# Attention pipeline one pair of blocks deeper, with the router weighting on GpSimd

## The chip, the core and the metric

The kernel runs on one core of a Trainium2 chip. The metric is the device time of one execution in microseconds, the median of several. The engines named below are TensorE (PE), VectorE (DVE), ScalarE (ACT), GpSimd (POOL) and the DMA queues that SyncE and GpSimd feed. Each engine works through its own instructions in order and waits on semaphores for the others.

## The reference

A transformer layer over 16 batches of 512 tokens of width 128. Three parts matter here:

- Routed linear attention. Each token goes to two of eight experts. Rows are sorted by expert; per block of 128 rows k and v are products with the expert's weights, q is shared. q and k are each the product of two small linear maps. Attention is linear, eight heads of 16:

```
attn = einsum('bihd,bjhd->bhij', q, k) * causal
intra = einsum('bhij,bjhe->bihe', attn, v)
inter = einsum('bihd,bhde->bihe', q, state)
state = state + einsum('bjhd,bjhe->bhde', k, v)
```

- The combination per token: `out = sum over the two choices of (row * router weight)`, then each head is divided by its root mean square, projected with `o_w`, scaled and added to x.
- The feed-forward entry: layer norm, modulation, `silu(h w1 + b1) * (h w2 + b2)` behind one linear map, and router logits for a mixture of eight experts, four chosen. The mixture itself follows and is not part of the change.

## The kernel before, in words

Three stages run one after the other: preparation and routing (to about 178 us), the attention block (178 to 907 us), the mixture of experts (to the end). The change is in the attention block, plus the place of some weights and constants.

The attention block works on 160 blocks of 128 rows, 40 for every four batches, two at a time: 80 pairs, numbered g. Every engine has the same loop over g written out (`for g in ITERATIONS`), and what it does for which pair in which order is fixed there. Index n is a block, n = 2g and 2g+1. For a pair:

- `turn` (line 966) transposes the loaded rows into bank 0; ScalarE's `keep_turned` (843) copies them to `turned`.
- `keys_values(n)` (978) is one product 128x128 by 384 columns into bank 1: k through its first map, k through its second map, v. ScalarE copies the first third to `k1s` (850) and the last to `vx` (855), VectorE multiplies the second third with `k1s` to `kf` (1136). The next `keys_values` may overwrite bank 1 only after `kf`.
- `turn_k` (985) transposes `kf` into bank 0, and `split_heads` (864) copies it twice, even and odd heads, to `kx`.
- `scores` (995) fills the wide four banks; VectorE's `mask_scores` (1142) masks them to `att`, one instruction of 128x1024 per block.
- `mask_k` (871), `states` (1016, k times v), VectorE's `sum_state` (1154, `su`), and GpSimd's `sum_masked` (756, `sm`) carry the state; `mask_q` (1162) makes `qm`; `carried` (1027) and `attend` (1035) write the outputs into bank 2, which are copied, turned back (1046), copied and stored.

Beside the pairs run the posts, the work per batch once its rows are stored. There are two slots per pair, slot = 2g and 2g+1. `at(step, slot)` says which batch has its step in this slot: step + J1[b], where J1[b] = J1[0] + 10 b (PERIOD = 10), and J1[0] is 42 + GATHER = 58 before. So one batch takes ten slots, five pairs. Steps of a batch: eight gathers on GpSimd (765) at -16 to -9; weighting by the router weight on ScalarE (893, eight instructions) at -8; sum of the two choices on GpSimd (778); squares on ScalarE (900); sums over a head on VectorE (1196); `invert`, ten dependent short steps that give the inverse root (1179 to 1187) for the heads of batch b and the layer norm of batch b-1, the last of which gives `offset` (1210); the normalising product (1216). From step 0 all of it goes through bank 3: turned heads, `jt` (904), projection, `jm` (908), turned again, `x_all` (1223) and the norm's statistics, `js` (915), the turning of `js`, `jh` (921), first linear map, two products (1058) with their ScalarE passes, `hq` (1237), router products (1102), and the copy of the logits (1244). `states` also uses bank 3, so before it TensorE waits (`emptied`) until the last post has been read out.

After pair 79 the loop goes on with posts alone until LAST = J1[15] + 18, slot 226. `choose` picks the feed-forward experts for the first ten batches at four of the late slots. SyncE stores the outputs of pair g-1 and loads rows six pairs ahead, in one queue.

Of the kernel before, what the change touches and what calls it, by code (L numbers as in the profile page):

```python
# [14 lines left out]
P = 128  # L15
D = 128
# [36 lines left out]
def adaln_block(nc, x, gate_wT, q_w, k_w, v_wT, fmT, norm_c, o_wT, lin0, lin0_b, s1w1, s1b1, s1w2, s1b2, fgateT,  # L53
                ew1, ew3, ew2, shw1, shw3, shw2, lin1, lin1_b, s2w1, s2b1, s2w2, s2b2, cT, wmod, out):
    ctx = ExitStack()
    with ctx:
# [26 lines left out]
        sel127 = sb("sel127", [P, P])  # L83
        reach = sb("reach", [P, 2, P])
        column = sb("column", [P, P])
        slot = sb("slot", [P, NBK])
        first = sb("first", [P, NBK])
        steps128 = sb("steps128", [P, NT * max(SUPER)])
        before = sb("before", [P, E, E])
        tri = sb("tri", [P, P], BF16)  # L90
        ones = sb("ones", [P, P], BF16)
# [31 lines left out]
        zero = ph.enter_context(nc.sbuf_tensor("zero", [P, 1, ZW], F32))  # L123
        stats = ph.enter_context(nc.sbuf_tensor("stats", [P, TILES, 6], F32))
# [116 lines left out]
        with nc.Block() as block:  # L241
            @block.sync
            def _(sp):
# [22 lines left out]
                for dst, src in ((oT[:, :], o_wT), (gF[:, :], fgateT), (kvv[:, :, 2 * P:3 * P], v_wT.rearrange("e c k -> c e k")),  # L266
# [79 lines left out]
            def _(act):  # L346
# [6 lines left out]
                for e in range(E):  # L353
                    act.wait_ge(s_fold, 2 + e)
                    act.activation(kvv[:, e, 0:P], bank[e % 4][:, 0:P], ACT.Copy)
                    act.activation(kvv[:, e, P:2 * P], bank[e % 4][:, P:2 * P], ACT.Copy).then_inc(s_wcopy, 1)
# [286 lines left out]
        turned = tb("turned", [P, 2, 2, 2, P])  # L643
        k1s = tb("k1s", [P, 2, P])
        kf = tb("kf", [P, 2, P])
        km = tb("km", [P, 2, P])
        kx = tb("kx", [P, 2, 2 * P])
        vx = tb("vx", [P, 4, 4, 4 * DK])
# [3 lines left out]
        sm = tb("sm", [P, 4, P])  # L652
# [7 lines left out]
        s_k1 = sem("k1_copied")  # L660
        s_ve = sem("values_copied")
# [20 lines left out]
        gst = tb("gst", [P, 2, NT * TOPA, D])  # L682
# [12 lines left out]
        s_g = [sem("rows_gathered0"), sem("rows_gathered1")]  # L695
# [11 lines left out]
        s_ne = sem("norm_variance")  # L707
# [14 lines left out]
        h_all = hq[:, :, D:ROW]  # L722


        PERIOD, GATHER = 10, 16
# [6 lines left out]
        CHOICES = [J1[9] + 17 + 2 * k for k in range(TOPF)]  # L732
# [11 lines left out]
        ITERATIONS = range(-2, LAST // 2 + 1)  # L744
# [4 lines left out]
        with nc.Block() as block:  # L749
            @block.gpsimd  # L750
            def _(pool):
                def sum_masked(n):
                    pool.wait_ge(s_su, n + 1)
                    if n >= 3:
                        pool.wait_ge(s_o, (n - 3) // 2 + 1)
                    pool.tensor_tensor(sm[:, n % 4, :], su[:, n % 4, :], headm[:, :], ALU.mult).then_inc(s_sm, 1)  # L756

                def gather(b, k):
                    u, s = b % 2, sum(b >= x for x in B0[1:])
                    if k == 0:  # L760
                        for i in range(2):
                            pool.wait_ge(s_os[i], 16 * ((C0[s + 1] // 2 + 1 - i) // 2))
                        if b >= 2:
                            pool.wait_ge(s_onT, b - 1)
                    pool.indirect_dma_start(gst[:, u, k, :], None, orow[s],  # L765
                                            bass.IndirectOffsetOnAxis(idxs[:, b * NT + k // TOPA, k % TOPA:k % TOPA + 1], 0),
                                            bounds_check=BLOCKS[s] * P - 1, oob_is_err=False).then_inc(s_g[u], 16)

                def post(slot):
# [4 lines left out]
                    b = at(-7, slot)  # L774
                    if b is not None:
                        gv = gst[:, b % 2, :, :].rearrange("p (i s) d -> p i s d", s=TOPA)
                        pool.wait_ge(s_gw, b + 1)
                        pool.tensor_tensor(gv[:, :, 0, :], gv[:, :, 0, :], gv[:, :, 1, :], ALU.add).then_inc(s_gs, 1)

# [3 lines left out]
                def scatters(slot):  # L783

                    for s in range(1, NS):
                        lo, hi = NT * TOPA * B0[s], NT * TOPA * B0[s + 1]
                        begin, end = C0[s - 1] - 4, C0[s] - 10
# [17 lines left out]
            def _(sp):  # L805
# [22 lines left out]
                for g in range(-2, PAIRS + 1):  # L828
                    if here(g - 1):
                        store(g - 1)  # L830
                    if 4 <= g + 6 < PAIRS:
                        load(g + 6)
# [4 lines left out]
            def _(act):  # L837
                def keep_turned(g):
                    act.wait_ge(s_t, g + 1)
                    if g >= 2:  # L840
                        act.wait_ge(s_s, g - 1)
# [762 lines left out]
```

## Time and profile before

| what | value |
|---|---|
| median of 3 runs | 1362.42 us (1359.58 to 1362.49) |
| profiled execution | 1364.42 us |
| its span | 1362.7 us |
| busy: PE, DVE, ACT, POOL | 80%, 65%, 50%, 43% |
| granted TensorE clock, mean | 0.895 |

The span runs from the first to the last instruction; the execution's own time is a little longer. Busy shares are means over stages with different limits, so they say little on the attention block alone. In the lines of the timeline the first number is the start in us, the second how long the line's instructions took together; what stands in brackets is how long the engine had been idle and what released it. "L1142" is line 1142 of the kernel. Matmuls overlap, so from one start to the next is the better measure for TensorE.

### The profile page before, as it was taken

The page shows a single profiled execution, that of the slowest core. Times are in us where ns is not written, and L with a number is a line of the kernel's source. Part 1 is how long each engine was busy: PE and PEld are TensorE (multiplying, and loading weights), DVE is VectorE, ACT ScalarE, POOL GpSimd, SP SyncE. Part 2 cuts the span into 40 slices and gives each one's busy share as a digit, 9 for nine tenths or more (in the row PEclk, how much of TensorE's full clock was granted, in tenths as well). Part 3 has the DMA queues.
Part 4 walks back from the last instruction along what each step waited for, and adds up shares of the span by engine and source line. Part 5 has one row for each costly group of instructions (what it writes and reads, how often), then busy time and mean ns, then how long its engine had stood idle before and what let it go on. Part 6 is the DMA issues. An engine that isn't in the chain of part 4 may idle for free. (4 is left out here: it accounts for less than half of the span.)

```text
span 1362.7 us, 27085 instructions
## 1 busy us (share of the span) xinstructions
PE 1093.7 (80%) x9330; PEld 781.4 (57%) x9330; DVE 879.8 (65%) x1823; ACT 683.2 (50%) x1653; POOL 589.9 (43%) x626
## 2 busy tenths in 40 slices
PE   2891159999888889988989856643999999999997
PEld 2571136666666666666666522312777776777774
DVE  5448856666677677877777673343666666666663
ACT  1461035555566666666666533321555555555553
POOL 2002724434766466543343354131555545455451
PEclk8895569999999999999999855556999999999997
DMA  9940223323433233322221110004233243242220
GB/s 315 375 173 32 92 81 111 95 83 99 119 97 97 75 104 101 93 78 67 60 73 45 36 31 24 8 0 114 79 97 112 70 122 87 70 139 70 82 66 15
DMA packets 83535, 125.71 MB, mean 92 GB/s; under 512 B 9040, under 2 KB 65872, under 8 KB 79312
## 3 DMA queue, kind: packets, MB, share of 16 engines
q1 hardware_dynamic: 73168, 98.86, 24.1%
q0 software_dynamic: 10240, 25.18, 5.7%
q8 instruction: 76, 1.25, 0.4%
q14 instruction: 51, 0.42, 0.1%
HBM read 71.32 MB, written 52.69 MB: 91 GB/s over the span
## 5 line engine op out<-in xcount | busy, mean ns | idle before, releaser
L1142 DVE SCALAR_TENSOR_TENSOR att<-reach,endrel,wide 128x1024 f32<-128x1024 f32 x160 | 204.4, 1277 | 139.2 <-PE wide L995 138.8
L1437 POOL TENSOR_TENSOR eg<-eg,hq 128x512 f32<-128x512 f32 x128 | 173.2, 1359 | 210.9 <-ACT eg L1532 182.8
L1561 DVE TENSOR_TENSOR epp<-ep,epp 128x512 fp32r<-128x512 f32 x160 | 149.2, 932 | 131.1 <-ACT epp L1537 129.6
L199 POOL DMA_INDIRECT routed_rows<-hq,idxs x128 | 135.5, 1059 | 155.3 <-DVEq L611 114.8
L756 POOL TENSOR_TENSOR sm<-su,headm 128x128 f32<-128x128 f32 x160 | 76.0, 475 | 234.1 <-DVE su L1154 232.3
L1481 PE MATMUL bank<-epp,w2p 128*128 128x512 f32 x480 | 156.7, 435 | 2.9 <-DVE epp L1561 2.9
L1537 ACT ACTIVATE epp<-ep 128x512 fp32r<-128x512 f32 x160 | 100.8, 630 | 105.4 <-DVE ep L1568 105.4
L978 PE MATMUL bank<-kvw,turned 128*128 x320 | 148.2, 545 | 4.7 <-ACT turned L843 3.5
L765 POOL DMA_INDIRECT gst<-attended_rows,idxs x128 | 133.9, 1046 | 33.6 <-issue 32.3
L850 ACT ACTIVATE k1s<-bank 128x128 f32<-128x128 f32 x160 | 44.3, 277 | 159.5 <-PE bank L978 159.5
L1481 PEld LDWEIGHTS bank<-epp,w2p 128*128 128x128 f32 x480 | 89.7, 190 | 40.2 <-issue 20.8
L1471 PE MATMUL bank<-hp,w1p 128*128 128x512 f32 x321 | 92.9, 398 | 9.7 <-DVE ep L1568 5.8
L995 PE MATMUL wide<-turned,kx 32*128 32x128 f32 x2560 | 95.4, 286 | 3.6 <-ACT kx L864 3.6
L864 ACT ACTIVATE kx<-bank,parity 128x256 f32<-128x256 f32 x160 | 66.7, 468 | 60.0 <-PE bank L985 59.9
L995 PEld LDWEIGHTS wide<-turned,kx 32*128 32x128 f32 x2560 | 80.1, 189 | 20.1 <-ACT kx L864 18.9
L1471 PE MATMUL wide<-hp,w3p 128*128 128x512 f32 x318 | 89.7, 390 | 0.0
L1035 PE MATMUL bank<-att,vx 128*32 128x128 f32 x2560 | 87.6, 278 | 0.0
L1532 ACT ACTIVATE eg<-bank 128x512 f32<-128x512 f32 x107 | 62.8, 586 | 30.4 <-PE wide L1471 15.4
L1471 PEld LDWEIGHTS bank<-hp,w1p 128*128 128x128 f32 x321 | 61.5, 192 | 24.0 <-DVE ep L1568 6.2
L1035 PEld LDWEIGHTS bank<-att,vx 128*32 128x32 f32 x2560 | 65.8, 110 | 11.3 <-issue 5.1
L1568 DVE TENSOR_TENSOR ep<-wide,eg 128x512 f32<-128x512 f32 x106 | 72.2, 681 | 0.0
L1471 PEld LDWEIGHTS wide<-hp,w3p 128*128 128x128 f32 x318 | 59.9, 188 | 12.9
(269 smaller groups left out, 2133.8 us busy)
## 6 DMA issues: line engine op xcount, KB each, us to landing
hq<-weight_rows SPq DMA_DIRECT2D x16, 2048.0 KB, 9.7
routed_rows<-zero SPq DMA_DIRECT2D x4, 5120.0 KB, 24.5
rows<-routed_rows SPq DMA_DIRECT2D x80, 256.0 KB, 2.9
attended_rows<-ob SPq DMA_DIRECT2D x80, 128.0 KB
out<-fin SPq DMA_DIRECT2D x16, 256.0 KB, 2.4
routed_rows<-hq,idxs POOLq DMA_INDIRECT x128, 2.4
gst<-attended_rows,idxs POOLq DMA_INDIRECT x128
kw_raw<-in_k_w SPq DMA_DIRECT2D x1, 512.0 KB, 5.2
```

Source lines behind the costliest of these rows:

```text
L199: pool.indirect_dma_start(hs[s], bass.IndirectOffsetOnAxis(idxs[:, t, k:k + 1], 0), hq[:, t, :], None, bounds_check=BLOCKS[s] * P - 1, oob ...
L756: pool.tensor_tensor(sm[:, n % 4, :], su[:, n % 4, :], headm[:, :], ALU.mult).then_inc(s_sm, 1)
L765: pool.indirect_dma_start(gst[:, u, k, :], None, orow[s], bass.IndirectOffsetOnAxis(idxs[:, b * NT + k // TOPA, k % TOPA:k % TOPA + 1], 0) ...
L978: pe.matmul(bank[1][:, 0:KV], turned[:, n // 2 % 2, 0, n % 2, :], kvw[:, bass.ds(w, KV)], start=True, stop=True).then_inc(s_kv, 1)
L995: mm = pe.matmul(wide[:, p, (2 * a + par) * P:(2 * a + par + 1) * P], kx[r, par, a * P:(a + 1) * P], turned[r, g % 2, 1, a, :], start=True ...
L1035: mm = pe.matmul(bank[2][32 * p:32 * p + 32, n % 2 * P:(n % 2 + 1) * P], vx[:, n % 4, p, par * DK:(par + 2) * DK], att[:, n % 2, p, par * ...
L1142: dve.scalar_tensor_tensor(out=att[:, n % 2, :, :], in0=reach[:, :, :].rearrange("p a c -> p (a c)").unsqueeze(1) .to_broadcast([P, 4, 2 * ...
L1437: pool.tensor_tensor(g, g, rows_of(b % 2, n, n + 1), ALU.mult).then_inc(s_eu, 1)
L1471: mm = pe.matmul(ps[:, :], w[:, wk, n, :], hp[:, b % 2, hk, :], start=(wk + hk == 0), stop=(hk == 1))
L1481: mm = pe.matmul(bank[0][:, :], w2p[:, wk, n, :], epp[:, k % RING, hk, :], start=(n + wk + hk == 0), stop=(n == NU - 1 and hk == 1))
L1537: act.activation(epp[:, (k - 1) % RING, 0, :], ep[:, (k - 1) % RING, :], ACT.Copy).then_inc(s_eh, 1)
L1561: dve.tensor_tensor(epp[:, (k - 1) % RING, 1, :], ep[:, (k - 1) % RING, :], epp[:, (k - 1) % RING, 0, :], ALU.subtract).then_inc(s_el, 1)
```

## The change

- Products run two pairs ahead of the scores (`keys_values(2g+4)`), turned rows three ahead, `turn_k` and `states` one ahead. Rings grow with it: `turned` 3, `kf` and `km` 4, `sm` 6, `gst` 3.
- The 384 columns of the product are ordered k1, v, k2, and one ScalarE copy `keep_products` takes k1 and v together into `kvx`, in place of two. `kf` takes k1 from there.
- `states` goes into the first 256 columns of bank 1 instead of bank 3, so `emptied` on TensorE goes away; bank 3 belongs to the posts. `states(g+1)` waits for the `kf` of the pair two ahead.
- The weighting moves from ScalarE to GpSimd as two instructions of 128x512; the normalising product moves from VectorE to GpSimd as one.
- GATHER is 24, so J1[0] is 66 and LAST 234: all posts come eight slots later. The steps are spread anew (squares at -12, sums at -9, inverse steps 1 to 3, 4 and 5, 6 to 10 at -5, -4, -3; `js` at 8 and its turning at 9), the statistics of the norm use semaphores in place of `drain`, the four choices stand at slots 173, 175, 183, 185, and the loop starts at -3.
- Constants of the routing stage move into memory that is freed. GpSimd's `sum_masked` stands behind both slots' posts and scatters.

```diff
-        PERIOD, GATHER = 10, 16
+        PERIOD, GATHER = 10, 24
...
+                def weigh(b, k):
+                    part = gathered(b)[:, :, k, :]
+                    w = wslot[:, b * NT:(b + 1) * NT, k:k + 1].to_broadcast([P, NT, D])
+                    pool.tensor_tensor(part, part, w, ALU.mult).then_inc(s_gw, 1)
...
                 for g in ITERATIONS:          # GpSimd
                     for i in range(2):
                         post(2 * g + i)
-                        if here(g):
-                            sum_masked(2 * g + i)
                         scatters(2 * g + i)
+                    if here(g + 1):
+                        sum_masked(2 * g + 2)
+                        sum_masked(2 * g + 3)
...
+                def keep_products(n):
+                    act.wait_ge(s_kv, n + 1)
+                    if n >= 6:
+                        act.wait_ge(s_o, (n - 6) // 2 + 1)
+                    act.activation(kvx[:, n % 6, :, :, 0:DK],
+                                   bank[1][:, 0:2 * P].rearrange("q (m h d) -> q m h d", m=2, d=DK),
                                    ACT.Copy).then_inc(s_ve, 1)
...
                 def states(g):
-                    emptied(2 * g - 2)
-                    emptied(2 * g - 1)
+                    pe.wait_ge(s_kf, min(2 * g + 4, NBK))
```

TensorE's order in one round, before and after:

```
before: keys_values(2g+2) turn(g+2) states(g) turn_outputs(g-1) keys_values(2g+3)
        post(2g) post(2g+1) carried(g) turn_k(g+1) attend(g) scores(g+1)
after:  keys_values(2g+4) turn_outputs(g-1) turn_k(g+1) post(2g) keys_values(2g+5)
        turn(g+3) carried(g) states(g+1) post(2g+1) attend(g) scores(g+1)
```

ScalarE's after: `keep_outputs(g-1) keep_products(2g+4) output_rows(g-1) split_heads(g+1) keep_products(2g+5) post(2g) keep_turned(g+3) mask_k(2g+4) mask_k(2g+5) post(2g+1)`.

VectorE's after: `mask_scores(2g) k_features(2g+4) mask_scores(2g+1) k_features(2g+5) emptied(2g) post(2g) sum_state x2 mask_q x2 post(2g+1)`. Here `emptied` holds the addition into `x_all` and the copy of the logits, and `post` the rest:

```diff
-                    b = at(-5, slot, NB + 1)
-                    if b is not None:
-                        invert(b, *((1, 5), (5, 8))[half])
-                    b = at(-4, slot, NB + 1)
-                    if b is not None:
-                        if half == 0:
-                            invert(b, 8, 11)
...
+                    for step, ops in ((-5, (1, 4)), (-4, (4, 6)), (-3, (6, CHAIN + 1))):
+                        b = at(step, slot, NB + 1)
+                        if b is not None:
+                            invert(b, *ops)
+                            if step == -3 and b:
+                                dve.scalar_tensor_tensor(out=offset[:, :], in0=mv[:, :, 0], scalar=-1.0,
```

## Rows read from the trace of the kernel before

**Rows 1.** The head of the page.

```profile
span 1362.7 us, 27085 instructions
```

**Rows 2.** Three windows of the attention block; columns: each engine's busy us (count), PEclk, DMA.

```profile
192.00:414.00 222.00, 197.43 (x2780) 143.19 (x2779) 152.37 (x301) 125.56 (x386) 114.32 (x145) 0.99 0.33 99
414.00:779.00 365.00, 326.47 (x4140) 232.65 (x4140) 268.46 (x606) 233.32 (x671) 172.87 (x216) 0.99 0.26 75
779.00:907.00 128.00, 83.67 (x211) 37.69 (x210) 53.20 (x182) 45.48 (x101) 39.74 (x37) 0.54 0.07 18
```

**Rows 3.** Timeline of one pair without posts.

```profile
199.66 0.91 PE L978 MATMUL bank<-kvw,turned 128*128 x2
199.80 1.28 DVE L1142 SCALAR_TENSOR_TENSOR att<-reach,endrel,wide 128x1024 f32<-128x1024 f32 x1 [1.84 <-PE wide L995]
...
201.15 0.29 DVE L1136 TENSOR_TENSOR kf<-bank,k1s 128x128 f32<-128x128 f32 x1
201.30 0.38 PE L1046 MATMUL bank<-ident,oTs 128*128 128x128 f32 x2
201.50 0.80 DVE L1154 SCALAR_TENSOR_TENSOR su<-su,carry,bank 128x128 f32<-128x128 f32 x2
201.63 0.91 PE L978 MATMUL bank<-kvw,turned 128*128 x2
...
202.40 0.74 PE L1027 MATMUL bank<-qm,sm 128*128 128x128 f32 x4
...
203.60 0.81 DVE L1162 SCALAR_TENSOR_TENSOR qm<-column,erel,turned 128x128 f32<-128x128 f32 x2
203.75 0.33 PE L985 MATMUL bank<-ident,kf 128*128 128x128 f32 x1 [0.50 <-DVE kf L1136]
204.11 0.84 ACT L864 ACTIVATE kx<-bank,parity 128x256 f32<-128x256 f32 x2 [0.80 <-PE bank L985]
205.01 1.17 PE L995 MATMUL wide<-turned,kx 32*128 32x128 f32 x32
206.12 0.91 PE L978 MATMUL bank<-kvw,turned 128*128 x2
```

**Rows 4.** Timeline of a pair with posts.

```profile
509.76 2.44 ACT L893 ACTIVATE gst<-gst,wslot 128x128 f32<-128x128 f32 x8
510.45 0.68 DVE L1223 TENSOR_TENSOR x_all<-bank,x_all 128x512 f32<-128x512 f32 x1
511.28 1.10 PE L1058 MATMUL bank<-jh,mat 128*128 128x512 f32 x2 [1.43 <-DVE x_all L1223]
512.28 1.27 POOL L778 TENSOR_TENSOR gst<-gst 128x512 f32<-128x512 f32 x1 [1.79 <-ACT gst L893]
512.57 1.01 DVE L1232 TENSOR_SCALAR var<-mv 128x4 f32<-128x4 f32 x1
```

**Rows 5.** Timeline of the stretch with posts alone.

```profile
795.10 0.60 ACT L904 ACTIVATE jt<-bank 128x512 f32<-128x512 f32 x1 [1.27 <-PE bank L1051]
...
818.42 0.60 ACT L904 ACTIVATE jt<-bank 128x512 f32<-128x512 f32 x1 [1.27 <-PE bank L1051]
...
832.58 1.88 PE L1102 MATMUL bank<-gF,hq 128*128 128x8 f32 x8 [0.92 <-DVE hq L1237]
832.89 0.20 DVE L1187 SCALAR_TENSOR_TENSOR inv<-tmp,inv 128x36 f32<-128x36 f32 x1
833.12 0.16 DVE L1210 SCALAR_TENSOR_TENSOR offset<-mv,inv 128x4 f32<-128x4 f32 x1
833.32 1.65 ACT L915 ACTIVATE js<-x_all,offset,inv 128x128 f32<-128x128 f32 x4 [3.79 <-DVE offset L1210]
835.02 1.11 PE L1051 MATMUL bank<-ident,js 128*128 128x128 f32 x4 [0.56 <-ACT js L915]
835.06 0.99 POOL L765 DMA_INDIRECT gst<-attended_rows,idxs  x1 [0.30 <-issue]
838.22 0.60 ACT L904 ACTIVATE jt<-bank 128x512 f32<-128x512 f32 x1 [1.27 <-PE bank L1051]
```

More of the change, by code:

```diff
@@ L693, in adaln_block @@
         mv = tb("mv", [P, NT, 2])
-        s_g = [sem("rows_gathered0"), sem("rows_gathered1")]
+        s_g = [sem(f"rows_gathered{i}") for i in range(3)]
         s_gw = sem("rows_weighted")
@@ L976, in keys_values @@
                         pe.wait_ge(s_kf, n)
-                        pe.wait_ge(s_ve, n)
-                    pe.matmul(bank[1][:, 0:KV], turned[:, n // 2 % 2, 0, n % 2, :], kvw[:, bass.ds(w, KV)], start=True,
+                    if n >= 4:
+                        pe.wait_ge(s_su, n // 2 * 2 - 2)
+                    pe.matmul(bank[1][:, 0:KV], turned[:, n // 2 % 3, 0, n % 2, :], kvw[:, bass.ds(w, KV)], start=True,
                               stop=True).then_inc(s_kv, 1)
@@ L1106, in _ @@
                 for g in ITERATIONS:
-                    if here(g + 1):
-                        keys_values(2 * g + 2)
                     if here(g + 2):
-                        turn(g + 2)
-                    if here(g):
-                        states(g)
+                        keys_values(2 * g + 4)
                     if here(g - 1):
@@ L1115, in _ @@
                     if here(g + 1):
-                        keys_values(2 * g + 3)
+                        turn_k(g + 1)
                     post(2 * g)
-                    post(2 * g + 1)
+                    if here(g + 2):
+                        keys_values(2 * g + 5)
+                    if here(g + 3):
+                        turn(g + 3)
                     if here(g):
@@ L1121, in _ @@
                     if here(g + 1):
-                        turn_k(g + 1)
+                        states(g + 1)
+                    post(2 * g + 1)
                     if here(g):
@@ L1219, in post @@
-                    b = at(2, slot)
-                    if b is not None and half == 1:
-                        dve.wait_ge(s_yT, b + 1)
-                        xb = x_all[:, b * NT:(b + 1) * NT, :]
-                        dve.tensor_tensor(xb, bank[3][:, :].rearrange("p (i d) -> p i d", d=D), xb,
-                                          ALU.add).then_inc(s_x2, 1)
                         dve.wait_ge(s_x2, b + 1)
                         for i in range(NT):
-                            dve.bn_stats(bst[:, i, :], x_all[:, b * NT + i, :])
-                        dve.drain()
+                            ins = dve.bn_stats(bst[:, i, :], x_all[:, b * NT + i, :])
@@ L1229, in post @@
+                        ins.then_inc(s_ne, 1)
+                        dve.wait_ge(s_ne, 2 * b + 1)
                         for i in range(NT):
-                            dve.bn_aggr(mv[:, i, :], bst[:, i, :])
-                        dve.drain()
-                        dve.tensor_scalar(var[:, NT * H:NV], mv[:, :, 1], EPS, None, ALU.add).then_inc(s_ne, 1)
-                        dve.wait_ge(s_ne, b + 1)
-                    b = at(15, slot)
-                    if b is not None and half == 1:
+                            ins = dve.bn_aggr(mv[:, i, :], bst[:, i, :])
@@ L1236, in post @@
+                        ins.then_inc(s_ne, 1)
+                    b = at(5 + PERIOD, slot)
+                    if b is not None:
                         dve.wait_ge(s_w2, b + 1)
```

259 lines of the change are left out of this document (126 added, 133 removed).

## The prediction

> **What bounds the kernel now.** I read the page's head first: 1362.7 us of span, 27085 instructions [rows 1]. The profiled execution took 1364.42 us, so 1.7 us lie around the span; the median shown is 1362.42. The sum below is made on that execution, and its difference is put on the median. Next I cut the span where the attention block changes character [rows 2]. From 192 to 414 us (pairs 0 to 32) TensorE is busy 197 of 222 us; from 414 to 779 (pairs 33 to 79, with posts in nearly all) 326 of 365 us; from 779 to 907 there are only posts left, 211 matmul records in 128 us, and the granted clock is 0.54, near the 1.2 GHz level. The router and the experts behind 907 are not touched. So two things count: the time of a pair, and the length of that tail.
>
> Last I read the order of time inside a pair without posts [rows 3]. It lasts 6.46 us (199.66 to 206.12). TensorE's own starts give its parts: first product, turning of rows and states together 1.64, turned outputs 0.33, second product 0.77, so each group of four 128-column matmuls about 0.44; second `turn_k` to scores 1.26, scores 1.11. Without waits that is 5.7. The rest is one wait: the second half of `turn_k` starts at 203.75, 0.50 after TensorE could go on, released by VectorE's `kf`, which stands behind the 1.27 us `att`. In the tail nothing overlaps: all jobs go through bank 3 one after another, one batch per 19.8 us (jt at 818.42 and 838.22) [rows 5].
>
> **The change, part by part.**
>
> *Pair without posts.* The turned k now comes a pair later, so the 0.50 wait at `turn_k` goes. But bank 1 still has one buffer: `keys_values(2g+5)` waits for `kf(2g+4)`. In the trace `kf` starts 1.49 after the first product and takes 0.29 [rows 3]. One copy of 128x256 replaces two of 128x128; I bound it by the `kx` row, 0.42 for one of that size. It would end 1.37 after the product, but VectorE's first `att` ends at 1.41 too, so `kf` still ends near 1.75 and the second product starts at 1.81. Between the two stand only outputs 0.33 and `turn_k` 0.22: a new wait of 0.5. Second product to 2.57, `turn` (held by `split_heads`, 0.84 behind the copy and the output rows, to 2.65) to 3.1, carried to 3.6. `states` waits for `kf(2g+5)`, which the second round trip gives at 3.54: from 3.60, to 4.05; attend to 5.06, scores to 6.16. So 6.16 for 6.46, 0.3 less. Bounds: 5.7 (TensorE alone) and 6.46 (nothing won). For pairs 0 to 32: 33 x 6.16 = 203.3, plus 2.5 for register loads and the first inverse steps, 205.8 against 222.4: -16.6. The 222.4 holds one pair of 8 us at a low clock and the 2.44 us of weighting on ScalarE, which there stood in front of `split_heads` [rows 4].
>
> *Prologue.* Two products more run before the first scores, each a round trip of 1.8 [rows 3], at the low clock a little more: +4.2 (bounds 3.6 and 5).
>
> *Pairs with posts.* Five pairs make one batch. (a) Turned heads, 0.44, hide in the new wait; the projection is 1.10 long, 0.93 to the next start (the products' 0.91 overlap their follower by 0.15 in the same way [rows 3]): 7.1. (b) `lin0` waits for `x_all`, which VectorE starts only behind `kf` at 3.54 and needs 0.68 [rows 4]: 7.4. (c) two products, the first covers the wait and adds 0.43, the second 0.93: 7.5. (d) router products hide in the wait: 6.2. But on VectorE the logits' copy and two inverse steps follow `kf` to 4.2, the sums wait for `states` to 4.25, sums and masks of q take 0.80 and up to 0.81 [rows 3], and then come five more steps of 0.23 and the offset [rows 5]: 7.1, where the next `att` was due at 6.3. (e) So `att` is 0.75 late and the second product starts at 2.56. ScalarE copies it by 3.9, and has Square (estimated at 0.65 from the 0.60 of `jt`) and `js` 1.65 [rows 5] in one slot behind that; TensorE turns `js` in the same pair, where before two slots lay between. The turn waits until 6.15; with 0.44, attend 1.01 and scores 1.11 the pair takes 8.7. Sum 36.9 for five, against 365 us / 47 pairs x 5 = 38.8 [rows 2].
>
> *GpSimd's new work.* It gets two weightings and the normalising product, each like its 1.27 us sum [rows 4]; ScalarE loses 2.44, VectorE one product. GpSimd was busy 172.87 of the 365 us [rows 2], 18.4 for five pairs; three products more (3.8), some 0.3 between its DMA issues [rows 5] and, in the first pairs, up to ten scatters of 1.3 leave it inside 37 us. `sum_masked` stands behind them in its queue, but carried products of the next pair need it 3 us into that pair, so it has that slack. The collision is dearer: with GpSimd's product running, VectorE's 128x4 `var` took 1.01 [rows 4], where a 128x4 `offset` takes 0.16 [rows 5]. In (c) the sums start at 4.68 behind the delayed `states`, `sm` and one gather (0.99 and 0.30 of issue [rows 5]) follow, and by my estimate the second weighting starts about 7.44 and VectorE's third inverse step about 7.48. If it is caught, the next `att` is 1.25 late, (d) takes 7.35 and five pairs 38.2. It is even odds; I take the middle, 37.6. Pairs 33 to 79: the first eight, with few posts since they start eight slots later, 57; the rest 292; together 349 against 364.8: -15.7 (bounds -20.5 and -10).
>
> The Trainium skill, GPSIMD Engine Reference, section Specifications, says that GpSimd's SBUF interfaces are "Shared with VectorE (contention with DVE instructions in a 2-port perf mode or with two SBUF inputs)". The trace agrees for the `var` row; by the rule the masked scores, which read PSUM and one SBUF operand, would be left alone, and the collision would stay confined to inverse steps and masks of q.
>
> *Tail.* The posts come eight slots later, so when the pairs end six batches have their heads still to turn, not five. One more turn of the bank: +19.8. The first four choices of experts cost 23.3 - 19.8 = 3.5 there before (jt 795.10 to 818.42 to 838.22 [rows 5]); spread over two batches they fit in VectorE's idle time: -3.5. The first stretch starts with one product fewer: -0.7 net. Then the order on VectorE. Before, seven inverse steps stood ahead of the wait for the router's products: offset 833.12, `js` 833.32, and the turn at 835.02, 2.44 after the router's start at 832.58. Now steps 4 to 10 stand behind the copy of the logits, which waits for the router's 1.88: 1.92, 0.22 for the copy (estimated from the steps beside it), 7 x 0.23, 0.20 from offset to `js`, 1.65, 0.06: the turn comes 5.66 after the router. That is 3.2 a batch and nothing covers it, since the bank's next user is this turn. Six times beyond the first stretch, 19.3. Sum 19.8 - 3.5 - 0.7 + 19.3 = +34.9 (bounds 31 and 39; 15.6 if the steps cost nothing).
>
> **Sum.** -16.6 + 4.2 - 15.7 + 34.9 = +6.8. Span 1369.5, the median 1369.2.
>
> **The rivals.** *Faster, by the round trip.* Both trips of bank 1 lie on a pair's path. If `kf` is out 1.68 after the product, not 1.81, each of about 50 pairs loses 0.26: -13, and 1356. It decides early: 6.8 us are gone at 0.07 a trip. For it: a copy and a semaphore less. Against: the `att` ahead of `kf` ends at 1.41 whatever ScalarE does. *Break-even:* no collision and VectorE on time in (d): 0.7 and a little for each of 7.4 batches, 1362. For it: the steps are short and `sm` collides rarely. *Collisions:* the weightings catch VectorE in (c) and the choices in the tail: 38.2 for five pairs, +4.6, and 1.3 in each of three tail batches, 1378. *The pipeline gives nothing:* the one buffer of bank 1 sets the pair at 6.46 as before; 10 us less won, 1379.
>
> **How the numbers follow.** Forecast 0.40, faster by the round trip 0.27, break-even 0.15, collisions 0.12, nothing gained 0.06. What a measurement of this kernel can tell from no change is 0.2%, 2.7 us. Faster 0.27, within 0.15, slower 0.58. The range 1353 to 1380 holds all but the ends of the cases, since pairs without posts alone may err by 0.15 x 33 and the tail by 4; the forecast's own is 1364 to 1376.
>
> **What would show it.** `turn_k` without a wait, and a wait of about 0.5 of the second product on `kf`; pairs of 6.16 early; the first `att` near 196; a turn of `js` that waits on ScalarE in pair (e); jt in the tail 23 us apart, six of them, with inverse steps behind the copy of the logits; about 163 us from the last attend to the router block where now it is 128. It is wrong if the tail's batches stay near 20 us, or if five pairs take under 36.

## The result, and the profile after

The changed kernel takes 1400.06 us (median of 8 runs, 1393.23 to 1400.79) against 1362.32 us (8 runs of the kernel before): ratio 1.0267 [1.0248, 1.0286], 2.7% slower. The forecast was 1369 us with a range to 1380. The direction was right, the size was not: +37.7 us where +6.8 were forecast.

The profiled execution took 1402.03 us. The head of its page:

```profile
span 1399.9 us, 26473 instructions
```

The attention block cut as in [rows 2], again pairs 0 to 32, pairs with posts, posts alone (the cuts lie where the block's parts now lie, so each is a little longer or shorter by itself):

```profile
196.60:410.00 213.40, 192.81 (x2771) 145.94 (x2772) 150.17 (x277) 110.47 (x298) 117.44 (x152) 0.99 0.34 104
410.00:784.00 374.00, 330.50 (x4143) 242.03 (x4144) 279.79 (x602) 195.81 (x502) 195.09 (x237) 0.96 0.25 71
784.00:946.00 162.00, 92.95 (x198) 40.85 (x196) 55.55 (x192) 38.34 (x69) 55.61 (x52) 0.52 0.05 14
```

The middle window grew, although VectorE has one operation less per batch and ScalarE eight; its granted clock fell from 0.99 to 0.96. Measured between the same events in both traces (first `att`, `att` of pair 33, first matmul of the last `attend`, the next stage's first ScalarE copy):

| stretch | before | after | difference | forecast |
|---|---|---|---|---|
| to the first `att` | 191.8 | 196.7 | +4.9 | +4.2 |
| pairs 0 to 32 | 222.4 | 213.4 | -9.0 | -16.6 |
| pairs 33 to 79 | 364.8 | 371.9 | +7.1 | -15.7 |
| last attend to the next stage | 128.4 | 163.8 | +35.4 | +34.9 |
| the rest | 455.3 | 454.3 | -1.1 | 0 |

Prologue and tail came as forecast. Of the 30.5 us missed, 22.8 lie in pairs 33 to 79 and 7.6 in pairs 0 to 32, of which pairs 30 and 31 already have posts and took 8.06 and 8.03 us. Five pairs took 38.5 us among pairs 40 to 49 and 41.7 from pair 60 on, where 37.6 were forecast. One kind of pair sticks out: (c), the one in which VectorE has `hq` and the first inverse steps, took 10.64 us late in the block (forecast 7.5) and 8.8 to 8.9 us before. (d), (e), (a) and (b) took 8.33, 7.95, 7.26 and 7.35.

Pair (c) at its longest, in the timeline of the changed kernel:

```profile
667.35 0.74 DVE L1229 SCALAR_TENSOR_TENSOR hq<-bank,bias,js 128x512 f32<-128x512 f32 x1
667.56 1.04 POOL L765 DMA_INDIRECT gst<-attended_rows,idxs  x1 [0.28 <-issue]
...
668.01 1.70 DVE L1236 TENSOR_SCALAR var<-mv 128x4 f32<-128x4 f32 x1
668.62 1.05 POOL L775 TENSOR_TENSOR gst<-gst,wslot 128x512 f32<-128x512 f32 x1
...
669.84 1.04 POOL L765 DMA_INDIRECT gst<-attended_rows,idxs  x1 [0.16 <-issue]
...
670.20 2.04 DVE L1183 SCALAR_TENSOR_TENSOR tmp<-tmp,var 128x36 f32<-128x36 f32 x1
...
670.91 1.27 POOL L793 TENSOR_TENSOR gst<-gst 128x512 f32<-128x512 f32 x1
672.28 1.28 DVE L1143 SCALAR_TENSOR_TENSOR att<-reach,endrel,wide 128x1024 f32<-128x1024 f32 x1
...
673.95 1.64 PE L990 MATMUL bank<-kvw,turned 128*128 x2 [3.03 <-issue]
675.39 1.06 PE L977 MATMUL bank<-ident,rows 128*128 128x128 f32 x4
```

The reader is to see two short VectorE operations that are not short: `var` of 128x4 elements takes 1.70 us and the third inverse step 2.04, where the same operations take 0.15 and 0.20 elsewhere. Each begins inside a gather of GpSimd and ends within 0.06 us of the end of the GpSimd product behind that gather (668.62 + 1.05 = 669.67; 670.91 + 1.27 = 672.18). Such an operation is called held here. The next `att` starts right after, at 672.28, some 3.3 us late; it holds `kf`, that holds bank 1, and TensorE stands for 3.03 us. The second price follows: after that wait the same product takes 1.64 us for 0.91 and the turning 1.06 for 0.60. The granted clock by windows (the column before the last two) shows why:

```profile
661.50:668.80 7.30, 7.30 (x93) 4.87 (x89) 5.79 (x10) 3.79 (x10) 2.16 (x4) 1.00 0.21 56
670.50:673.90 3.40, 0.42 (x4) 0.33 (x3) 3.37 (x4) 0.62 (x2) 1.65 (x2) 0.94 0.21 58
673.90:676.50 2.60, 2.55 (x8) 1.84 (x9) 1.50 (x4) 0.40 (x2) 0.00 (x0) 0.50 0.00 0
```

Full clock while TensorE was busy, then 0.42 us of work in 3.4, then 0.50: the 1.2 GHz level.

Why the pair was 8.9 us before pair 55: GpSimd still had scatters (`routed_rows`) then, and one of them lay between the weighting and the next gather. The changed kernel, pair 50:

```profile
545.33 1.07 POOL L765 DMA_INDIRECT gst<-attended_rows,idxs  x1 [0.31 <-issue]
545.75 1.76 DVE L1236 TENSOR_SCALAR var<-mv 128x4 f32<-128x4 f32 x1
546.42 1.05 POOL L775 TENSOR_TENSOR gst<-gst,wslot 128x512 f32<-128x512 f32 x1
...
547.64 1.03 POOL L199 DMA_INDIRECT routed_rows<-hq,idxs  x1 [0.17 <-issue]
...
548.00 0.20 DVE L1183 SCALAR_TENSOR_TENSOR tmp<-tmp,var 128x36 f32<-128x36 f32 x1
548.23 1.28 DVE L1143 SCALAR_TENSOR_TENSOR att<-reach,endrel,wide 128x1024 f32<-128x1024 f32 x1
```

One long hold, and none in the scatter: the third step starts 0.36 us into it, as far as it does into the gather at 669.84, but no product stands right behind and it takes 0.20. The scatters end and the pair gets 1.8 us longer, so less work on GpSimd made it slower.

Not every VectorE operation on SBUF (the on-chip memory that both engines read) is held. The norm's statistics, `bst`, read SBUF alone and started inside a product 33 times in this trace; each took 0.27 to 0.29 us, as elsewhere:

```profile
659.70 1.09 POOL L775 TENSOR_TENSOR gst<-gst,wslot 128x512 f32<-128x512 f32 x1
659.81 0.86 DVE L1220 BATCH_NORM_STATS2 bst<-x_all 128x6 f32<-128x128 f32 x4
```

A pair without posts, changed kernel:

```profile
228.19 0.91 PE L990 MATMUL bank<-kvw,turned 128*128 x2
...
229.61 0.28 DVE L1135 TENSOR_TENSOR kf<-bank,kvx 128x128 f32<-128x128 f32 x1
...
230.09 0.91 PE L990 MATMUL bank<-kvw,turned 128*128 x2 [0.54 <-issue]
...
231.79 0.71 PE L1018 MATMUL bank<-kvx,km 128*128 128x128 f32 x4
...
232.44 1.08 PE L1037 MATMUL bank<-att,kvx 128*32 128x128 f32 x32
...
234.55 0.91 PE L990 MATMUL bank<-kvw,turned 128*128 x2
```

It lasts 6.36 us (228.19 to 234.55) where [rows 3] has 6.46. The forecast wait is there, 0.54. The product starts 0.20 behind the end of `kf` (229.89 to 230.09), where 0.06 had been taken, but `states` still starts 3.60 behind the first product, as forecast. From `states` to `attend` it is 0.65, where 0.45 had been taken, and that is the whole difference between 6.36 and the forecast 6.16.

The tail, changed kernel, one batch. `jt` follows `jt` at 22.95 us, where [rows 5] has 19.80:

```profile
844.37 0.60 ACT L916 ACTIVATE jt<-bank 128x512 f32<-128x512 f32 x1 [1.27 <-PE bank L1053]
...
857.73 0.75 DVE L1229 SCALAR_TENSOR_TENSOR hq<-bank,bias,js 128x512 f32<-128x512 f32 x1 [6.62 <-PE bank L1060]
...
858.53 1.88 PE L1102 MATMUL bank<-gF,hq 128*128 128x8 f32 x8 [0.84 <-DVE hq L1229]
...
860.51 0.19 DVE L1200 COPY lg<-bank 128x32 f32<-128x32 f32 x1 [1.28 <-PE bank L1102]
...
862.22 0.16 DVE L1243 SCALAR_TENSOR_TENSOR offset<-mv,inv 128x4 f32<-128x4 f32 x1
...
862.42 1.65 ACT L927 ACTIVATE js<-x_all,offset,inv 128x128 f32<-128x128 f32 x4 [6.34 <-DVE offset L1243]
...
864.12 1.12 PE L1053 MATMUL bank<-ident,js 128*128 128x128 f32 x4 [3.71 <-ACT js L927]
```

The turn of `js` starts 5.59 after the router products; in [rows 5] it is 2.44. VectorE waited 6.62 us ahead of `hq` with nothing in its queue that it was allowed to do.

### The profile page after: what moved, and what is told of

It is laid out like the page before. It is cut to its first block and busy times, and to the rows that moved or that the text cites. A ratio compares the mean times of both kernels' runs of the same rounds, so it can differ in the third digit from the quotient of the medians.

```text
span 1399.9 us, 26473 instructions
## 1 busy us (share of the span) xinstructions
PE 1106.6 (79%) x9330; PEld 798.9 (57%) x9330; DVE 893.0 (64%) x1807; ACT 624.6 (45%) x1365; POOL 633.5 (45%) x674
## 3 DMA queue, kind: packets, MB, share of 16 engines
q8 instruction: 76, 1.25, 0.4%
## 5 line engine op out<-in xcount | busy, mean ns | idle before, releaser
L199 POOL DMA_INDIRECT routed_rows<-hq,idxs x128 | 131.7, 1029 | 158.7 <-DVEq L611 114.8
L990 PE MATMUL bank<-kvw,turned 128*128 x320 | 151.6, 557 | 55.4 <-issue 50.8
L875 ACT ACTIVATE kvx<-bank 128x256 f32<-128x256 f32 x160 | 61.3, 383 | 198.5 <-PE bank L990 198.5
L1155 DVE SCALAR_TENSOR_TENSOR su<-su,carry,bank 128x128 f32<-128x128 f32 x160 | 55.6, 347 | 69.5 <-PE bank L1018 62.2
L990 PEld LDWEIGHTS bank<-kvw,turned 128*128 128x128 f32 x320 | 49.8, 194 | 86.3 <-issue 76.9
L1037 PE MATMUL bank<-att,kvx 128*32 128x128 f32 x2560 | 88.6, 280 | 0.0
L1037 PEld LDWEIGHTS bank<-att,kvx 128*32 128x32 f32 x2560 | 66.7, 112 | 28.1 <-issue 22.3
L1530 ACT ACTIVATE eg<-bank 128x512 f32<-128x512 f32 x107 | 62.7, 586 | 31.0 <-PE wide L1469 15.9
L1135 DVE TENSOR_TENSOR kf<-bank,kvx 128x128 f32<-128x128 f32 x160 | 46.2, 289 | 44.4 <-ACT kvx L875 44.4
L1469 PEld LDWEIGHTS bank<-hp,w1p 128*128 128x128 f32 x321 | 61.5, 192 | 22.8 <-DVE ep L1566 5.4
```

Source lines behind the costliest of these rows:

```text
L199: pool.indirect_dma_start(hs[s], bass.IndirectOffsetOnAxis(idxs[:, t, k:k + 1], 0), hq[:, t, :], None, bounds_check=BLOCKS[s] * P - 1, oob ...
L990: pe.matmul(bank[1][:, 0:KV], turned[:, n // 2 % 3, 0, n % 2, :], kvw[:, bass.ds(w, KV)], start=True, stop=True).then_inc(s_kv, 1)
L1037: mm = pe.matmul(bank[2][32 * p:32 * p + 32, n % 2 * P:(n % 2 + 1) * P], v[:, (4 * p + par) * DK:(4 * p + par + 2) * DK], att[:, n % 2, p, ...
L1469: mm = pe.matmul(ps[:, :], w[:, wk, n, :], hp[:, b % 2, hk, :], start=(wk + hk == 0), stop=(hk == 1))
```

## The experiments

Two theories were held against each other throughout. *Collision:* the pairs are long because GpSimd's products meet VectorE's inverse steps. *Structure:* the later posts, the order of the steps and the deeper pipeline cost the time by themselves. Each time below has its ratio to the kernel before on the same chip. The single pairs are medians from pair 55 on, to within 0.02; sums for five pairs are means from pair 60 on.

| kernel | us | ratio [95%] | pairs (c) (d) (e) (a) (b), late in the block | last attend to next stage |
|---|---|---|---|---|
| after | 1400.06 | 1.0267 [1.0248, 1.0286] | 10.64 8.33 7.95 7.26 7.35 | 163.8 |
| logits' copy late | 1393.27 | 1.0215 [1.0198, 1.0232] | 10.63 7.69 7.99 7.26 7.35 | 155.5 |
| small products | 1361.01 | 0.9997 [0.9979, 1.0016] | 7.43 6.86 7.95 7.26 7.35 | 160.8 |
| weighting on ScalarE | 1384.06 | 1.0137 [1.0119, 1.0155] | 7.43 7.98 7.95 7.25 7.35 | 162.4 |
| before, posts later | 1373.04 | 1.0065 [1.0049, 1.0082] | (another order) | 144.3 |
| steps early | 1361.72 | 1.0007 [0.9982, 1.0032] | 8.85 6.37 7.95 7.26 7.35 | 144.6 |
| gathers first | 1375.09 | 1.0096 [1.0062, 1.0130] | 7.44 6.85 7.95 7.26 7.35 | 164.2 |
| rearranged | 1337.11 | 0.9813 [0.9760, 0.9867] | (rotated) 36.16 for five | 136.8 |
| rearranged, ScalarE | 1367.55 | 1.0041 [1.0019, 1.0063] | (rotated) 39.28 for five | 141.8 |
| rearranged, ScalarE spread | 1334.54 | 0.9779 [0.9733, 0.9826] | (rotated) 36.17 for five | 136.5 |
| products first | 1378.34 | 1.0096 [1.0057, 1.0136] | 8.37 6.85 7.95 7.26 7.35 | 160.8 |

**The logits' copy late.** The changed kernel with VectorE's copy of the logits behind the inverse steps and the offset.

```diff
-                    b = at(6 + PERIOD, slot)      # ahead of the steps, in emptied
+                    b = at(7 + PERIOD, slot)      # behind the steps, in post
                     if b is not None:
                         dve.wait_ge(s_rl, b + 1)
                         dve.tensor_copy(lg[...], bank[3][...]).then_inc(s_rlc, 1)
```

> The changed kernel with one edit on VectorE: the copy of the logits (wait for the router products included) stands behind inverse steps 6 to 10 and the offset, not ahead of step 4. Theory A (the tail's batch is longer because seven inverse steps stand behind that copy): jt in the tail 19.8 us apart in place of 22.95, and seven turns of js each come 3.2 us earlier, so about 1400 - 22 = 1378. Rival (the eight later slots alone make the tail, and the bank's order is what it was): jt stays 22.9 apart, 1400.

Measured 1393.27 us, the tail 8.3 us shorter, `jt` at 21.60. The seven steps now run beside the router products, but the period did not fall back to 19.8:

```profile
851.12 1.88 PE L1102 MATMUL bank<-gF,hq 128*128 128x8 f32 x8 [0.84 <-DVE hq L1224]
...
853.46 0.16 DVE L1238 SCALAR_TENSOR_TENSOR offset<-mv,inv 128x4 f32<-128x4 f32 x1
...
855.36 1.12 PE L1053 MATMUL bank<-ident,js 128*128 128x128 f32 x4 [2.36 <-ACT js L927]
```

All ten steps stand behind `hq` and need 2.5 us; the turn comes 4.24 after the router, still 1.8 more than in [rows 5]. The expectation overlooked that, and missed. The mechanism (steps on the path of bank 3) stands.

**Small products.** The two weightings and the sum on GpSimd work on the first of each 128 columns only; the rest stays unweighted and unsummed.

```diff
-                    part = gathered(b)[:, :, k, :]
+                    part = gathered(b)[:, :, k, 0:1]
...
-                        pool.tensor_tensor(gv[:, :, 0, :], gv[:, :, 0, :], gv[:, :, 1, :], ALU.add).then_inc(s_gs, 1)
+                        pool.tensor_tensor(gv[:, :, 0, 0:1], gv[:, :, 0, 0:1], gv[:, :, 1, 0:1], ALU.add).then_inc(s_gs, 1)
```

> The changed kernel with GpSimd's two weightings and its sum of the two choices done on the first column alone; the rest of these rows is left unweighted and unsummed. All waits and the order stay. Theory B (VectorE is held in pair (c) while GpSimd's long SBUF products run, and TensorE then waits for kf): the pair with slots 0 and 1 falls from 10.6 us to 7.5 to 8.5 in the last five batches and from 8.9 to about 7.7 in the ones before, the next pair from 8.1 to about 7; 20 to 25 us less, about 1377. If only the gathers hold VectorE: 1395. Rival C (the ring through the one buffer of bank 1 is itself too slow for pairs with posts): the pairs stay as they are, 1400.

Measured 1361.01 us, 16 less than expected. Last attend comes at 746.7 for 781.9: 35 us of the pairs are the collisions, 3.3 of them before pair 33 (pairs 30 and 31). Five pairs take 36.85; the forecast without collisions was 36.9. The same place in its timeline, with the gather there and no long product behind it:

```profile
646.96 1.03 POOL L765 DMA_INDIRECT gst<-attended_rows,idxs  x1 [0.28 <-issue]
647.41 0.15 DVE L1236 TENSOR_SCALAR var<-mv 128x4 f32<-128x4 f32 x1
647.60 0.38 DVE L1178 TENSOR_SCALAR inv<-var 128x36 int32<-128x36 int32 x1
```

`var` takes 0.15 there. But a gather alone can hold a little: `inv` starts 0.64 into it and takes 0.38 us, to the gather's end, where it takes 0.18 elsewhere. The changed kernel has the same eight times with another gather or a scatter next in the queue, so that no product can be the cause:

```profile
776.23 1.04 POOL L765 DMA_INDIRECT gst<-attended_rows,idxs  x1 [0.19 <-issue]
776.81 0.43 DVE L1214 TENSOR_SCALAR var<-var 128x32 f32<-128x32 f32 x1
777.57 1.00 POOL L765 DMA_INDIRECT gst<-attended_rows,idxs  x1 [0.30 <-issue]
```

This operation takes 0.18 elsewhere. In these rows a gather alone costs 0.2 to 0.3 us; the long holds need the product.

**Weighting on ScalarE.** The changed kernel with the weighting of before, eight instructions of ScalarE, 14 slots ahead of the turned heads.

```diff
-                        weigh(b, 0)      # GpSimd, step -15; weigh(b, 1) at step -14
+                    b = at(-14, slot)    # ScalarE
+                        for k in range(NT * TOPA):
+                            ins = act.activation(gst[:, u, k, :], gst[:, u, k, :], ACT.Copy, scale=wslot[...])
```

> The changed kernel with the router weighting back on ScalarE, eight instructions in slot -14. Theory B: two of GpSimd's products go, the pair with slots 0 and 1 falls by 1 to 2 us, and ScalarE's 2.44 us delay turned rows and masks of k in the pair behind by 0.5 to 1: 5 to 10 us less, about 1392. Rival C: only ScalarE's extra time is seen, 1400 to 1410.

Measured 1384.06 us: 16 less than after, not the 39 of the small products, and 8 less than expected. Pair (c) falls to 7.43, but three pairs (e) of 10.1 to 10.3 us come in, and they are collisions too. GpSimd's sum of the two choices now holds the seventh inverse step in the pair (d) ahead (1.15 us at 666.98 for 0.20), and its `sum_masked` the next two (0.38 each). TensorE then waits 2.16 us, to 670.99, and from 672.5 to 679.3 its granted clock is 0.51. After a wait of 2.17 us that ended at 633.02 the clock was 1.00 over the next 8 us and pair (e) took 7.95.

**Before, posts later.** The kernel before with all posts eight slots later and nothing else.

```diff
-                J1.append(max(J1[-1] + PERIOD if J1 else 0, C0[s + 1] + 2 + GATHER))
+                J1.append(max(J1[-1] + PERIOD if J1 else 0, C0[s + 1] + 2 + GATHER + 8))
```

> The kernel before with all posts eight slots later and nothing else. It prices the later start alone. By the tail's 19.8 us for ten slots +15.8, less what four pairs gain that have no posts now (8.0 against 6.44 us, about -6): +10, 1372. If a later start were free: 1362.

Measured 1373.04 us, as expected. The stretch behind the last attend is 144.3 us for 128.4: +15.9. That the prediction had 19.8 - 3.5 - 0.7 = 15.6 is luck: its -3.5 stands for choices spread over two batches, which this kernel does not have, and one of its batches still takes 23.43. What eight slots alone did is one gap of 19.8 between `jt` more, and 12.1 us for 16.2 from the last attend to the next `jt`.

**Steps early.** The changed kernel with the steps one slot earlier and ahead of `hq`, the logits' copy last.

```diff
-                    for step, ops in ((-5, (1, 4)), (-4, (4, 6)), (-3, (6, CHAIN + 1))):
+                    for step, ops in ((-6, (1, 4)), (-5, (4, 8)), (-4, (8, CHAIN + 1))):
```

> The changed kernel with the variance and inverse steps 1 to 3 one slot earlier, steps 4 to 7 in the slot of hq but ahead of it, steps 8 to 10 with the offset one slot earlier, and the copy of the logits behind them. The late copy alone brought jt only to 21.6 apart, since all ten steps stood behind hq; here seven run while VectorE waits for the product, as in the kernel before. Theory A: jt 19.8 apart, the tail 22 shorter than in the changed kernel; the products of GpSimd still hit steps 4 to 7 in the pair with slots 0 and 1, so pairs stay long: about 1375. Rival: another link of the tail sets 21.6, about 1390.

Measured 1361.72 us, 13 less than expected. `jt` comes every 19.87 us (once 20.51) and the tail is 144.6, 19.2 less than in the changed kernel: 17.7 between and behind the `jt`, 1.5 ahead of the first. Seven of ten steps now fill VectorE's idle time, and only three follow `hq`. The other half of the gain is in the pairs, 351.6 for 371.9 us from pair 33 on: pair (c) has one hold of 1.69 to 1.73 us in place of two, takes 8.85, and pair (d) takes 6.37. Its timeline also shows the holds 65 us after the last `att`, in the stretch with posts alone (the product behind the second hold is again 1.27 us long):

```profile
821.20 1.04 POOL L765 DMA_INDIRECT gst<-attended_rows,idxs  x1 [0.15 <-issue]
...
821.66 1.70 DVE L1224 TENSOR_SCALAR var<-mv 128x4 f32<-128x4 f32 x1
822.27 1.05 POOL L775 TENSOR_TENSOR gst<-gst,wslot 128x512 f32<-128x512 f32 x1
...
823.84 2.04 DVE L1183 SCALAR_TENSOR_TENSOR tmp<-tmp,var 128x36 f32<-128x36 f32 x1
```

**Gathers first.** The changed kernel with the second weighting one slot later, so that both gathers of the pair stand ahead of it.

```diff
-                    b = at(-14, slot)
-                    if b is not None:
-                        weigh(b, 1)
                     b = at(-13, slot)
                     if b is not None:
+                        weigh(b, 1)
```

> The changed kernel with GpSimd's second weighting moved by one slot, so that both gathers of this pair go first and the weighting and the sum run in the first 3.5 us of the next pair, when VectorE masks scores out of PSUM. Same work, nothing left out. Theory B (what costs is where these two products fall, not their time): the pair with slots 0 and 1 falls from 10.6 to 7.5 and the next from 8.1 to about 7, as with the small products: about 1365. Rival (GpSimd's load is too high, and sm comes late wherever they stand): 1385 or more.

Measured 1375.09 us: 25 less for the same instructions on the same engines. The products fall beside `att` and `kf`, and pair (c) takes 7.44. From pair 55 on five pairs take 36.85, the same as with the small products, so it is not the length of GpSimd's work that costs. The 1365 expected were missed by 10: up to pair 54 a product holds a step in pair (d) for 1.15 us or so, and (d) takes 7.91.

**Products first.** The opposite move: weighting and sum one behind the other, both gathers behind them.

```diff
-                    for k in range(NT * TOPA):    # gathers, ahead of the products
-                        b = at(k - GATHER, slot)
-                        if b is not None:
-                            gather(b, k)
                     b = at(-15, slot)
...
-                    b = at(-13, slot)
-                    if b is not None:
                         pool.wait_ge(s_gw, 2 * b + 2)
                         pool.tensor_tensor(gv[:, :, 0, :], gv[:, :, 0, :], gv[:, :, 1, :], ALU.add).then_inc(s_gs, 1)
+                    for k in range(NT * TOPA):
...
```

> The changed kernel (1400.1 us) with one thing moved in GpSimd's queue: in the slots of pair (c) the second weighting and the sum stand one behind the other ahead of the two gathers, where now each stands right behind a gather. The same instructions, no other engine touched. Theory: a VectorE operation on SBUF that starts in a gather with a product queued behind it is held from there to the product's end (1.70 and 2.04 us measured); without the gather it is held only for what it overlaps of the product, at most 1.05 and 1.27. Then the two long holds of pair (c) fall to 2.3 us together or less, TensorE's 3-us wait becomes short enough to keep its clock, pairs (c) from the 55th on go from 10.6 to 8.5 to 9.3, and the time is 1385 to 1392. Rival: the gather plays no part and each product holds VectorE at its own place: pair (c) stays at 10 to 10.7 and the time within 4 us of 1400.

Measured 1378.34 us, below the expected 1385 to 1392; the rival at 1400 falls. The products now meet VectorE as well, but without a gather ahead:

```profile
660.01 1.08 POOL L775 TENSOR_TENSOR gst<-gst,wslot 128x512 f32<-128x512 f32 x1
660.12 0.74 DVE L1227 SCALAR_TENSOR_TENSOR hq<-bank,bias,js 128x512 f32<-128x512 f32 x1
...
660.78 0.34 DVE L1234 TENSOR_SCALAR var<-mv 128x4 f32<-128x4 f32 x1
661.16 0.18 DVE L1176 TENSOR_SCALAR inv<-var 128x36 int32<-128x36 int32 x1
661.17 1.29 POOL L787 TENSOR_TENSOR gst<-gst 128x512 f32<-128x512 f32 x1
661.37 1.14 DVE L1179 TENSOR_TENSOR tmp<-inv 128x36 f32<-128x36 f32 x1
```

`var` ends at 661.12 with the product, `tmp` at 662.51 with the sum: each held only while a product ran, 0.34 and 1.14 in place of 1.70 and 2.04. `hq`, which reads PSUM and one SBUF operand, ran through the product untouched. Pair (c) is 8.36 to 8.38 from pair 45 on, and the product behind the late `att` takes 0.91 us again, not 1.64.

**Rearranged.** Steps early, gathers ahead of the products, everything before the turned heads packed into 20 slots (four fewer).

```diff
-        PERIOD, GATHER = 10, 24
+        PERIOD, GATHER = 10, 20
...
-                    b = at(-15, slot)     # weigh(b, 0)
+                    b = at(-11, slot)
-                    b = at(-14, slot)     # weigh(b, 1);  sum at -13
+                    b = at(-9, slot)      # weigh(b, 1) and sum
-                    b = at(-12, slot)     # squares;  sums over a head at -9
+                    b = at(-8, slot)      # squares;  sums over a head at -7
```

> The two edits together, and posts four slots earlier (GATHER 20; weighting, sum, squares and sums over a head closer to the heads' turning, so that GpSimd's products fall into pairs in which VectorE does no short SBUF steps, and Square and js stand in different pairs). If tail and collisions are both understood: jt 19.8 apart, five pairs with posts in about 35.5 us, no pair over 8.5, about 1325. If the gains do not add: 1340 to 1360.

Measured 1337.11 us, 1.9% faster than the kernel before, some 12 us above the expectation, about 6 of which are in pairs with posts at 36.2 for the 35.5 expected. The changed kernel gains once the placement is right. How much of that the deeper pipeline gains alone is not shown, since this run also starts the posts four slots earlier than the changed kernel.

**Rearranged, weighting on ScalarE.** The same kernel with the eight instructions of ScalarE in one slot.

```diff
+                    b = at(-10, slot)             # ScalarE's post, ahead of jt
+                        for k in range(NT * TOPA):
+                            ins = act.activation(gst[:, u, k, :], gst[:, u, k, :], ACT.Copy, scale=wslot[...])
```

> The rearranged kernel with the router weighting on ScalarE, eight instructions in slot -10. It prices the move of the weighting to GpSimd alone, once nothing collides. By the 2.44 us on ScalarE in one pair of five, in front of turned rows and masks of k, of which the ring hides part: 0.3 to 1.2 us a batch in the pairs, 3 to 14 us more than the rearranged kernel. If the move is worth nothing: the same within 3 us.

Measured 1367.55 us, 30 more, where 3 to 14 were expected. The slot chosen is also that of `jt`, and the weighting stands ahead of it:

```profile
628.86 2.43 ACT L906 ACTIVATE gst<-gst,wslot 128x128 f32<-128x128 f32 x8
...
631.20 0.58 ACT L917 ACTIVATE jt<-bank 128x512 f32<-128x512 f32 x1
...
631.83 1.49 PE L1061 MATMUL bank<-jt,oT 128*128 128x512 f32 x2 [1.77 <-ACT jt L917]
```

TensorE waits about 1.8 us for `jt`, its granted clock over the next 4.7 us is 0.64, and the pair takes 10.8 us in some rounds and 9.2 in the others, for 7.2. So this run said nothing on which engine should weigh; the next one was made for that.

**Rearranged, weighting on ScalarE spread.** The eight instructions as three, three and two in three successive slots, each behind the posts that are due there.

```diff
+                    for step, part in ((-11, range(0, 3)), (-10, range(3, 6)), (-9, range(6, NT * TOPA))):
+                        b = at(step, slot)
+                        if b is not None:
...
+                            for k in part:
+                                ins = act.activation(gst[:, u, k, :], gst[:, u, k, :], ACT.Copy, scale=wslot[...])
```

> The rearranged kernel (1337.1 us) with the weighting on ScalarE again, but cut into pieces of three, three and two instructions in three successive slots, each behind the posts that are due there, where the run before put all eight (2.43 us) ahead of the copy jt. In that run TensorE waited 1.96 us for jt, its clock fell to the low level, and the pair took 9.2 to 10.8 us for 7.2. Theory: those 30 us were the place and not the engine. Then this one comes within 8 us of the rearranged kernel, 1337 to 1345, every pair within 0.4 of its own, and the change of engine is worth under 1%. Rival: ScalarE's 2.4 us a batch lie on the path wherever they stand: 8 full batches beside pairs and some in the tail add 15 to 25, 1352 to 1362.

Measured 1334.54 us, ratio 0.9779 [0.9733, 0.9826] beside 0.9813 [0.9760, 0.9867] with GpSimd: the two can't be told apart, with intervals of about 7 us to either side. ScalarE's pieces of 0.98, 0.98 and 0.69 us are hidden. The move of the weighting to GpSimd, a part of the change's name, is worth nothing that these intervals show in either direction; its place in a queue was worth 30 us.

## Why the prediction was wrong

- *What failed: "If it is caught, the next `att` is 1.25 late, (d) takes 7.35 and five pairs 38.2. It is even odds".* The place was nearly right: pair (c), where in the first two batches the second weighting holds the third inverse step, as forecast; in the third it holds the second step, from pair 45 on `var`, and from pair 55 on GpSimd's sum holds the third step besides. The price was not. 1.01 us had been read from [rows 4], where a product with no gather ahead held `var`, and the product's own length was taken as the most. In the new queue each of these products stands right behind a gather and VectorE is held from inside the gather: 1.70 and 2.04 us, one of them in every batch up to pair 54 and two from there (17 in the whole trace, 31.4 us together), not one at even odds. Then came what the sum had no term for: TensorE's wait of 3.03 us and half clock behind it. The small products show the whole as 35 us of pairs, products first what the gather ahead adds (1400 to 1378 together with the clock), gathers first that placement alone makes 25 us.
- *Pairs with posts otherwise.* Without collisions (small products): (a) 7.26, (b) 7.35, (c) 7.43, (d) 6.86, (e) 7.95, sum 36.85. Forecast 7.1, 7.4, 7.5, 6.2, 8.7, sum 36.9. (e) has 0.75 less and (d) 0.66 more, so that the sums agree so closely is luck.
- *Pair without posts:* forecast 6.16, measured 6.36. The wait of the second product on `kf` is there as forecast and `turn_k` has none. The term that was short is the one from `states` to `attend`, 0.65 for 0.45; why is open. The step from the end of `kf` to the product was short too, 0.20 for 0.06, but `states` came at 3.60 all the same. Of the 7.6 us missed in pairs 0 to 32, 3.3 are the collisions of pairs 30 and 31 (213.4 against 210.1 with small products), and 4.3 this term and the rest.
- *Prologue:* +4.9 for +4.2.
- *Tail:* right, +35.4 for +34.9, and the `jt` rows of the changed kernel give the parts. There are six in the tail for five, the gaps are 22.94 or 22.95, forecast 23, and the choices show in none of them, as forecast. The order of the steps is 17.7 (steps early), forecast 19.3. The first stretch, last attend to `jt`, is 16.6 for 16.2, where -0.7 had been taken.
- *The rivals.* Faster by the round trip had the product 0.13 sooner than the forecast; it came later. Of the others, collisions was the right mechanism, with chance 0.12 and 1378 us: too rare and too cheap.

The Trainium skill, page "SBUF — State Buffer", section "SBUF: two separate sides", calls the ports that VectorE and GpSimd share an exclusive lock: whichever starts first has it "for the whole instruction; the other fully blocks". Full blocking agrees with the long rows here, which end with the product to within 0.06 us. That the first to start gets it does not agree by the starts in the trace: `var` begins at 668.01, 0.61 ahead of the product at 668.62, and waits for it all the same. But the profile's spans on GpSimd are rough, so the product may begin before its row does. As the prediction expected, what reads PSUM was left alone.

Left open is what inside the gather starts the hold. The rows narrow it: with the weighting or the sum right behind, all `var` and inverse steps of the changed kernel that began up to 0.25 us into the gather ran at their own length (ten), and all that began 0.31 us or more into it were held (seventeen). The low clock's part in pair (c) can only be estimated: TensorE was busy 2.55 of 2.60 us at 0.50, work of about 1.3 us at full clock, so about 1.3 of the 3.2 us by which 10.64 exceeds 7.43.

## What to carry to other kernels

When work moves to GpSimd, the question is not how long it is there but which VectorE operations of the kinds held here start during it and during the gather ahead of it; put such products beside VectorE work that reads PSUM (the matmuls' output memory), and not right behind a gather. Price a collision by the longest hold that the queue order allows, and add what TensorE loses if its wait costs the clock, as waits of 1.8 to 3.0 us did here, though not each of them. In a stretch where one buffer passes from job to job, everything queued in front of the operation that frees it is on the path: short steps belong ahead of the wait, in idle time.

## What the runs showed of the hardware that was not expected

- A 128x4 `TENSOR_SCALAR` on SBUF took 0.15 to 0.17 us alone or 0.45 us into a gather with no long product behind (647.41), 1.70 us when started in a gather with a long GpSimd product queued right behind it, 0.34 when started in a product itself; a 128x36 step 0.20, 2.04 and 1.14. The same lengths came in a stretch without attention work.
- A gather alone held a `TENSOR_SCALAR` that started 0.58 to 0.65 us into it, to the gather's end: 0.43 to 0.46 us for 0.18 (128x32, eight times in the changed kernel).
- Operations that read PSUM were never held: `att` 1.25 to 1.28 us, `hq` 0.74 to 0.75 and `kf` 0.28 to 0.29, with or without a GpSimd product beside them. Nor were the statistics `bst`, which read SBUF, at 0.27 to 0.29.
- A TensorE wait of 3.03 us at full load was followed by 2.6 us at a granted clock of 0.50, and one of about 1.8 us by 4.7 us at 0.64. Of two waits of 2.16 and 2.17 us (weighting on ScalarE) one was followed by 6.8 us at 0.51, the other by 8 us at 1.00, so the length of the wait alone did not decide.
- Of two GpSimd products of 128x512, the one whose second operand is a broadcast took 1.05 to 1.09 us, the other 1.27.
